# The first x of the front and the styles' parts prepared in the section of the coefficients, with W_in in four pieces over ScalarE's queue

## What was changed

In the section of the coefficients the styles are the first load of SyncE's queue, W_in is loaded in four pieces from ScalarE's queue, each rounded as it lands, and x of the first quad is loaded, rounded and split. VectorE cuts the styles before it multiplies the projection's weights with `ln_g` and `ln_b`. The rows of the first quad's styles are read back from DRAM in this section, into a tile that is zeroed there. The tiles of x and of the style rows move from the front to the program, so that both sections hold them. In the front the loads, the rounding and the split of the first x go, and the waits count one quad less. VectorE's wait for the rows of the layer norm (`consts`) moves from the start of the front to the last quarter of the first quad.

```diff
--- before.py
+++ after.py
@@ -94,28 +94,33 @@
         emb, emb_rest, emb_parts = m.sb("emb", [NB, DI]), m.sb("emb_rest", [NB, 2, DI]), m.sb("emb_parts", [NB, 3, DI], BF16)
         pick = m.sb("pick", [P, 4 * S])
         loaded, later_loaded, ones_ready, wx_ready, fold_ready, dve = (m.sem(n) for n in ("loaded", "later_loaded", "ones_ready", "wx_ready", "fold_ready", "dve"))
-        emb_loaded, emb_step = m.sem("emb_loaded"), m.sem("emb_step")
+        emb_loaded, emb_step, emb_out, emb_in, emb_zeroed, pick_loaded = (m.sem(n) for n in ("emb_loaded", "emb_step", "emb_out", "emb_in", "emb_zeroed", "pick_loaded"))
+        x_high, x_raw, x_low = k["x"]
+        x_loaded, x_rounded = m.sem("x_loaded"), m.sem("x_rounded")
         block = ctx.enter_context(nc.Block())
         win_high, win_raw, win_low = k["win"]
-        win_loaded, win_rounded = m.sem("win_loaded"), m.sem("win_rounded")
+        win_loaded, win_rounded = [m.sem(f"win_loaded{c}") for c in range(KC)], m.sem("win_rounded")
         later = [(k["unfold"][:], d["unfold"]), (k["temb"][:], d["temb"]), (k["ident"][:], d["ident"]), (k["bdt"][:], d["b_dt"]),
                  (k["alog"][:], d["A_log"]), (k["blockdt"][:], d["W_dt"]), (k["head_mask"][:], d["head_mask"]),
                  (k["pick_mask"][:], d["pick_mask"]), (k["conv_w"][:], d["conv_w"]), (k["conv_b"][:], d["conv_b"])]
 
         @block.sync
         def _(sp):
+            sp.dma_start(emb[:], d["style_rows"]).then_inc(emb_loaded, 16)
             for out, src in [(wx[:], d["Wx"]), (lng[:], d["ln_g"]), (lnb[:], d["ln_b"])]:
                 sp.dma_start(out, src).then_inc(loaded, 16)
-            sp.dma_start(win_raw[:], d["Win"][:, :, 0:DI]).then_inc(win_loaded, 16)
-            sp.dma_start(emb[:], d["style_rows"]).then_inc(emb_loaded, 16)
-            sp.dma_start(pick[:], d["pick_batch"]).then_inc(emb_loaded, 16)
+            sp.dma_start(x_raw[:, 0], d["xT"][0]).then_inc(x_loaded, 16)
+            sp.dma_start(pick[:], d["pick_batch"]).then_inc(pick_loaded, 16)
             for out, src in later:
                 sp.dma_start(out, src).then_inc(later_loaded, 16)
             sp.wait_ge(emb_step, 5)
             for part in range(3):
-                sp.dma_start(d["emb_parts"][:, 4 * part:4 * part + 4].rearrange("q b c -> q b c"), emb_parts[:, part]).then_inc(emb_loaded, 16)
+                sp.dma_start(d["emb_parts"][:, 4 * part:4 * part + 4].rearrange("q b c -> q b c"), emb_parts[:, part]).then_inc(emb_out, 16)
+            sp.wait_ge(emb_out, 16 * 3)
+            sp.wait_ge(emb_zeroed, 1)
+            sp.dma_start(k["emb"][0:12, 0], d["emb_parts"][0]).then_inc(emb_in, 16)
             sp.wait_ge(later_loaded, 16 * len(later))
-            sp.wait_ge(emb_loaded, 16 * 5)
+            sp.wait_ge(emb_in, 16)
 
         @block.tensor
         def _(pe):
@@ -133,11 +138,8 @@
             dv.wait_ge(wx_ready, 1)
             for i, value in enumerate((-0.5, 0.5, -1.0, 1.0)):
                 nc.vector.memset(k["powers"][:, i:i + 1], value).then_inc(dve, 1)
-            dv.wait_ge(loaded, 16 * 3)
-            nc.vector.tensor_tensor(k["wxg"][:, :, 0:NP], wx[:], over(lng[:].unsqueeze(2), [P, DC, NP]), ALU.mult).then_inc(wx_ready, 1)
-            nc.vector.tensor_tensor(wxb[:], wx[:], over(lnb[:].unsqueeze(2), [P, DC, NP]), ALU.mult).then_inc(wx_ready, 1)
-            dv.wait_ge(emb_loaded, 16 * 2)
-            nc.vector.tensor_copy(k["pick_batch"][:], pick[:]).then_inc(dve, 1)
+            nc.vector.memset(k["emb"][:], 0.0).then_inc(emb_zeroed, 1)
+            dv.wait_ge(emb_loaded, 16)
             for i in range(3):
                 rest = emb[:] if i == 0 else emb_rest[:, i - 1]
                 reached(dv, emb_step, 2 * i)
@@ -145,17 +147,28 @@
                 if i < 2:
                     dv.wait_ge(emb_step, 2 * i + 1)
                     nc.vector.tensor_tensor(emb_rest[:, i], rest, emb_parts[:, i], ALU.subtract).then_inc(emb_step, 1)
+            dv.wait_ge(loaded, 16 * 3)
+            nc.vector.tensor_tensor(k["wxg"][:, :, 0:NP], wx[:], over(lng[:].unsqueeze(2), [P, DC, NP]), ALU.mult).then_inc(wx_ready, 1)
+            nc.vector.tensor_tensor(wxb[:], wx[:], over(lnb[:].unsqueeze(2), [P, DC, NP]), ALU.mult).then_inc(wx_ready, 1)
+            dv.wait_ge(pick_loaded, 16)
+            nc.vector.tensor_copy(k["pick_batch"][:], pick[:]).then_inc(dve, 1)
             for c in range(KC):
                 dv.wait_ge(win_rounded, c + 1)
                 nc.vector.tensor_tensor(win_low[:, c], win_raw[:, c], win_high[:, c].bitcast(F32), ALU.subtract).then_inc(dve, 1)
+            dv.wait_ge(x_rounded, 1)
+            nc.vector.tensor_tensor(x_low[:, 0], x_raw[:, 0], x_high[:, 0].bitcast(F32), ALU.subtract).then_inc(dve, 1)
             dv.wait_ge(fold_ready, 1)
             nc.vector.tensor_copy(k["fold"][:], fold[:]).then_inc(dve, 1)
 
         @block.scalar
         def _(act):
-            act.wait_ge(win_loaded, 16)
             for c in range(KC):
+                act.dma_start(win_raw[:, c], d["Win"][:, c, 0:DI]).then_inc(win_loaded[c], 16)
+            for c in range(KC):
+                act.wait_ge(win_loaded[c], 16)
                 nc.scalar.activation(win_high[:, c], win_raw[:, c], ACT.Copy).then_inc(win_rounded, 1)
+            act.wait_ge(x_loaded, 16)
+            nc.scalar.activation(x_high[:, 0], x_raw[:, 0], ACT.Copy).then_inc(x_rounded, 1)
 
 
 def front(nc, d, k):
@@ -166,9 +179,8 @@
     with ExitStack() as ctx:
         m = Memory(nc, ctx, "fr_")
         win = (k["win"][0], k["win"][2])
-        x_high = m.sb("x_high", [P, 2, KC, 4 * S], F32R)
-        x_raw, x_low = m.twice("x_raw", "x_low", [P, 2, KC, 4 * S])
-        emb = m.sb("emb", [P, 2, DI], BF16)
+        x_high, x_raw, x_low = k["x"]
+        emb = k["emb"]
         conv = m.sb("conv", [P, 2, 4, S])
         xc = m.sb("xc", [P, 2, DC, 4 * S])
         xn = m.sb("xn", [P, 4, DI])
@@ -222,9 +234,6 @@
 
         @block.sync
         def _(sp):
-            sp.dma_start(x_raw[:, 0], d["xT"][0]).then_inc(x_loaded[0], 16)
-            sp.wait_ge(s["zeroed"], 1)
-            sp.dma_start(emb[0:12, 0], d["emb_parts"][0]).then_inc(emb_loaded[0], 16)
             for i, name in enumerate(("ln_g_row", "ln_b_row")):
                 sp.dma_start(rows[:, i], over(d[name], [P, DI])).then_inc(s["consts"], 16)
 
@@ -257,8 +266,8 @@
 
                 n = DC * q + c
                 if c == 0:
-                    pe.wait_ge(emb_loaded[par], 8 * q + 16 if par == 0 else 8 * q + 8)
-                    pe.wait_ge(s["x_split"], q + 1)
+                    reached(pe, emb_loaded[par], 8 * q if par == 0 else 8 * q + 8)
+                    reached(pe, s["x_split"], q)
 
                 reached(pe, s["conv_ready"], n - 1 if c < 2 else n - 4 if c == 2 else n - 2)
                 out = xr_ps[c % 3][:].rearrange("p b t -> p (b t)")
@@ -306,10 +315,8 @@
 
         @block.vector
         def _(dv):
-            nc.vector.memset(emb[:], 0.0).then_inc(s["zeroed"], 1)
             nc.vector.memset(stats[:], 0.0).then_inc(s["zeroed"], 1)
-            dv.wait_ge(s["zeroed"], 2)
-            dv.wait_ge(s["consts"], 32)
+            dv.wait_ge(s["zeroed"], 1)
 
             def taps(n, c):
                 dv.wait_ge(s["tap_ready"], n + 1)
@@ -343,7 +350,7 @@
 
             def split_x(q, p):
 
-                dv.wait_ge(s["x_rounded"], q + 1)
+                dv.wait_ge(s["x_rounded"], q)
                 nc.vector.tensor_tensor(x_low[:, p], x_raw[:, p], x_high[:, p].bitcast(F32), ALU.subtract).then_inc(s["x_split"], 1)
 
             def slot(q, par, b, j):
@@ -351,6 +358,8 @@
                 if is_main(q):
                     for c in (2 * b, 2 * b + 1):
                         taps(DC * q + c, c)
+                if isinstance(q, int) and q == 0 and b == 3:
+                    dv.wait_ge(s["consts"], 32)
                 if lagged(q, par, b, 1):
                     moment(*lagged(q, par, b, 1))
                     centre(*lagged(q, par, b, 1))
@@ -363,7 +372,6 @@
                     nc.vector.tensor_copy(k["proj"][:, bass.ds(older[0], 4)], proj_ps[:, 0:4 * NP].rearrange("p (b c) -> p b c", c=NP)).then_inc(s["proj_taken"], 1)
                 if b == 2 and not (isinstance(q, int) and q >= NQ - 1):
                     split_x(q + 1, 1 - par)
-            split_x(0, 0)
             steps(dv, slot)
 
         @block.scalar
@@ -395,7 +403,7 @@
 
             def round_x(q, p):
 
-                act.wait_ge(x_loaded[p], 8 * q + 16 if isinstance(p, int) and p == 0 else 8 * q + 8)
+                act.wait_ge(x_loaded[p], 8 * q if p == 0 else 8 * q + 8)
                 nc.scalar.activation(x_high[:, p], x_raw[:, p], ACT.Copy).then_inc(s["x_rounded"], 1)
 
             def take_projection(quad):
@@ -443,7 +451,6 @@
                 if b == 3 and lagged(q, par, 0, 4):
                     keep_stats(*lagged(q, par, 0, 4))
 
-            round_x(0, 0)
             steps(act, slot)
 
         @block.gpsimd
@@ -1781,6 +1788,8 @@
```

(2 more changed lines are left out.)

## The program it belongs to

```python
xr, gate = jnp.split(x @ W_in.T, 2, axis=-1)
xr = xr + t_emb[:, None, :]                      # t_emb: the styles, (64, 1024)
xc = silu(causal_conv4(xr, W_conv) + b_conv)
xn = layernorm(xc) * ln_g + ln_b
Bm, Cm, dt = jnp.split(xn @ W_xproj.T, 3, axis=-1)
# then the scan over S, gate, W_out, residual, and the attention layer
```

## Where the time went without the edit

| | us |
|---|---|
| time, median of 3 runs | 3791.94 (3787.96 to 3793.8) |
| the profiled execution: its time, its span | 3789.0, 3787.4 |
| TensorE busy over the span | 3527.4 (93%) |
| VectorE busy | 2867.5 (76%) |
| ScalarE busy | 1434.5 (38%) |
| GpSimd busy | 1620.9 (43%) |

### Profiler output for the unedited kernel

One profiled execution on the slowest core, in us unless ns is written; L12 is line 12 of the kernel. 1 busy time (PEld: TensorE's weight loads), 2 busy tenths in 40 slices (PEclk: granted clock), 3 DMA queues, 4 the chain that ended last, 5 costly groups with the idle time before them and its releaser, 6 DMA issues. The chain is left out here.

```text
span 3787.4 us, 63995 instructions
## 1 busy us (share of the span) xinstructions
PE 3527.4 (93%) x21992; PEld 2199.5 (58%) x21992; DVE 2867.5 (76%) x3425; ACT 1434.5 (38%) x3671; POOL 1620.9 (43%) x1323
## 2 busy tenths in 40 slices
PE   6999994599999999999998999979999999999997
PEld 5767763333333333333334788867777777777776
DVE  6898886699999999999997655546555565555654
ACT  3887875111111111111111112235555555555554
POOL 0888887266566666666663300012222222221221
PEclk9999996699999999999998999989999999999999
DMA  2454545578888888888886676633233232232321
GB/s 97 174 187 169 182 172 219 110 183 191 187 187 201 187 187 190 186 187 202 185 189 244 210 255 249 239 107 103 84 89 102 88 103 81 90 102 88 101 67 55
DMA packets 296204, 589.85 MB, mean 156 GB/s; under 512 B 62208, under 2 KB 111984, under 8 KB 278128
## 3 DMA queue, kind: packets, MB, share of 16 engines
q1 hardware_dynamic: 243312, 487.05, 47.1%
q10 hardware_dynamic: 47616, 83.91, 7.3%
q0 software_dynamic: 5120, 16.78, 1.1%
HBM read 399.88 MB, written 187.70 MB: 155 GB/s over the span
## 5 line engine op out<-in xcount | busy, mean ns | idle before, releaser
L923 DVE CUSTOM_DVE_ANT_0 sc_state<-sc_state,sc_bx_ps,sc_kc 128x1024 f32<-128x1024 f32 x1016 | 1285.1, 1340 | 8.6 <-PE sc_bx_ps L852 7.3
L880 PE MATMUL sc_y_ps<-sc_state,sc_c_cols 128*32 128x512 f32 x4088 | 545.5, 606 | 1.8 <-POOL sc_c_cols L822 1.8
L852 PEld LDWEIGHTS sc_bx_ps<-sc_x_rows,sc_b_rows 48*128 48x128 bf16 x2048 | 98.1, 92 | 649.3 <-DVE sc_state L923 386.7
L852 PE MATMUL sc_bx_ps<-sc_x_rows,sc_b_rows 48*128 48x512 bf16 x2048 | 400.3, 388 | 35.2 <-POOL sc_b_rows L814 32.1
L955 ACT ACTIVATE sc_gate<-sc_gate_ps 128x512 f32<-128x512 f32 x128 | 76.7, 599 | 935.7 <-issue 855.7
L1555 ACT ACTIVATE at_probs<-at_scores,at_less 128x128 f32<-128x128 f32 x1024 | 363.5, 402 | 83.1 <-DVE at_less L1666 83.1
L319 DVE SCALAR_TENSOR_TENSOR fr_conv<-fr_xr_ps,conv_w,fr_conv 128x508 f32<-128x508 f32 (+2 forms) x384 | 283.7, 742 | 56.8 <-ACT fr_conv L375 46.9
L1299 POOL TENSOR_TENSOR scales<-scales,at_x 128x512 f32<-128x512 f32 x64 | 81.2, 1269 | 501.5 <-DVE scales L1686 501.5
L814 POOL TENSOR_TENSOR sc_b_rows<-sc_b_rows,sc_mask 112x1024 bf16<-112x1024 bf16 x128 | 271.0, 2139 | 54.2 <-DMA sc_b_rows<-bparts 54.1
L1290 POOL TENSOR_TENSOR at_norm<-at_var,powers 128x1 f32<-128x1 f32 x64 | 41.5, 648 | 552.1 <-DVE at_var L1638 551.8
L1555 ACT ACTIVATION_READ_ACCUMULATOR at_probs<-at_scores,at_less 128x1 f32 x1024 | 247.7, 242 | 0.0
(11 more groups left out here) (270 smaller groups left out, 7510.1 us busy)
## 6 DMA issues: line engine op xcount, KB each, us to landing
sc_x_rows<-xparts SPq DMA_DIRECT2D x384, 256.0 KB, 7.5
xparts<-fr_parts SPq DMA_DIRECT2D x384, 128.0 KB, 1.7
xn<-fr_xn SPq DMA_DIRECT2D x64, 512.0 KB, 2.6
sc_dx<-xn SPq DMA_DIRECT2D x256, 128.0 KB, 9.0
gate<-sc_gate ACTq DMA_DIRECT2D x128, 256.0 KB, 6.2
y<-sc_y ACTq DMA_DIRECT2D x256, 128.0 KB, 4.4
me_y<-y SPq DMA_DIRECT2D x32, 1024.0 KB, 9.3
me_gate<-gate SPq DMA_DIRECT2D x64, 512.0 KB, 7.1
```

The source lines that it names most:

```text
L852: mm = pe.matmul(bx_ps[g][:, dh * 512:(dh + 1) * 512], b_rows[rows, par, g, t], x_rows[rows, par, g, t * 512:(t + 1) * 512], start=True, s ...
L880: mm = pe.matmul(y_ps[t // 4][rows, :], c_cols[:, at_par, g, t], state[:, t % 2, g, dh * 512:(dh + 1) * 512], start=t % 4 == 0, stop=t % 4 ...
L923: op = nc.vector._custom_dve(bass.dve_ops.TENSOR_ADD_SAT, out=state[:, t % 2, g], in0=over(zero[:], [P, DI]) if n % NTB == 0 and t == 0 el ...
```

## Expected

Only the prologue was taken to bound the kernel: first product near 17.8 us instead of 35.2, 17.4 us less, later work keeping its length. So 3792 - 17.5 = 3774.5 us, range 3768 to 3781.

## Timing with the edit

The kernel needs nearly the same time, 0.35% less.

The changed kernel takes 3775.0 us (median of 7 runs, 3771.62 to 3779.35), the kernel before 3787.96 us over its 7 runs beside them (3785.85 to 3793.8). The ratio is 0.9965, with a 95% interval of 0.9954 to 0.9976: faster by 0.35%, that is 13.3 us, between 9 and 17 us. The forecast time, 3774.5 us, was met, but the saving behind it was forecast as 17.5 us from a first median of 3791.94 us.

A forecast was written before the change was run, and what follows sets the result against it.

The forecast's parts named there:

- the saving behind it: Whole kernel: first product of the front 17.4 us earlier, so 17.5 us off a time of 3792 us.
- the start of the front bounds the kernel here: Prologue: nothing else bounds the kernel where the change acts, as TensorE does no front product until the first x is split.
- later work follows at its length: After the front's first product: later work is relative to this start and keeps its length, giving 3792 - 17.5 us.
- x's way and the wait for the layer norm's rows made up the path of 13.1 us: Section's end to first product, 13.1 us: x is asked for, rounded and split; the split also waits for layer norm rows.
- the section would end near 17.3 us: Section of the coefficients: ends near 17.3 us, set by the fold; first product about 0.5 us later, near 17.8.
- the styles' landing at about 4 us: Start of the section: styles here at about 4 us, their 4.6 us of casts and subtractions ending near 8.6.
- the fold's start near 10: Fold's products in the section: start near 10 us, take 7.0 us as before, end at about 17.
- x would land near 12 us: x's load in the section: lands near 12 us at W_in's pace, rounded by about 14, split by about 16.5.
- The style rows, forecast for 16.5 us: Section of the coefficients: the way of the style parts through DRAM ends near 16.5 us.
- the first group of products might run at full pace: Start of the front: the first group of products may run at full pace, worth up to 1 us.
- The strongest case for a slower kernel: Shifted start moves low-clock stretches: one more 95 us slice at six tenths costs some 30 us, about 3805 us; slower 0.03.

## Afterwards

### Why the time came near the prediction, and why its steps did not

The main cause of the gain: preparation of the front's first product left the way between two sections. In the kernel before, x of the first quad (four batches) was loaded, rounded and split only behind the section of the coefficients, the program's first block, and the first product of the front, the next block, came 13.14 us after that section's end, at 35.19 us. In the changed kernel it comes 0.32 us after the end, at 21.77 us, and the end itself hardly moved (22.05 to 21.45 us). These 13.4 us agree with the timed gain of 13.3 us (ratio 0.9965, interval 0.9954 to 0.9976, that is 9 to 17 us).

x is about half of it. With x alone moved in the kernel before, the first product came 7.24 us earlier. The other 6.18 us are the rest of the change: 2.87 us, as the rows of the styles are read back inside the section and no longer behind it, and 3.31 us, as the section that holds x's split ends earlier (21.45 instead of 24.76 us). For the second part the order on VectorE counts: with the styles cut late again in the changed kernel, the first product came 4.23 us later.

| kernel | section ends, us | first product, us | between | ratio to before |
|---|---|---|---|---|
| before | 22.05 | 35.19 | 13.14 | 1 |
| before, only the wait for the layer norm's rows moved | 22.67 | 32.20 | 9.53 | one run, 3794.02 us |
| before, only x moved | 24.76 | 27.95 | 3.19 | 0.9981 (0.9971 to 0.9990) |
| changed, x back in the front | 19.01 | 28.42 | 9.41 | 0.9984 (0.9975 to 0.9992) |
| changed, styles cut late on VectorE | 25.68 | 26.00 | 0.32 | one run, 3784.66 us |
| changed, W_in in one load | 21.92 | 22.24 | 0.32 | one run, 3780.91 us |
| changed | 21.45 | 21.77 | 0.32 | 0.9965 (0.9954 to 0.9976) |
| changed, pick matrix cast later on VectorE | 18.98 | 19.30 | 0.32 | one run, 3779.29 us |

The pick matrix is the other factor of the product that adds the style rows; VectorE casts it. Point by point:

- That the start of the front bounds the kernel here was right; that later work follows at its length fits the times, within their width. The changed kernel, the kernel before with x alone moved, and the changed kernel with x put back had their first product earlier by 13.4, 7.2 and 6.8 us, and took 13.3, 7.2 and 6.1 us less (the ratios, times 3788, 3792 and 3793 us), each to within some 4 us. In the one traced execution of each, the way from the first product of the front to the first of the next block (projections) took 612.7 us before and 615.1 us after, so 2.3 us were lost there in this pair; whether the change or the execution made them was not tested.
- That x's way and the wait for the layer norm's rows made up the path of 13.1 us was right. With x alone moved the first product came 7.24 us earlier; with x alone put back into the changed kernel, 6.65 us later. With the wait for the rows alone moved, the path was 3.6 us shorter. Behind these two the style rows come next: with x alone moved, they held the first product back to 3.19 us behind the section's end.
- That the section would end near 17.3 us, set by the fold's products (TensorE folding `ln_g` and `ln_b` into the projection), was wrong; this is the step that failed. It ended at 21.45 us, set by VectorE, 4.2 us later. The prediction put the styles' landing at about 4 us and the fold's start near 10. In the kernel before the styles had taken 8.9 us to land, behind W_in; no row of it showed 4 us. They began to be cut at 6.64 us, and the fold started at 12.35 and ended at 19.38: some 2.3 us of the miss. The other 1.8 us are VectorE's: the sum followed TensorE alone and did not add up VectorE's chain in its order: 4.6 us of cutting, the weights, a wait of 1.9 us for the pick matrix, 4.6 us of W_in's splits, 2.3 us of x's, and the copy. With the pick matrix cast behind the splits the first product came at 19.30 us, and only then did the fold's products come last, by 0.1 us.
- That x would land near 12 us was a slip in the sum: at the pace it names, 2 MB in 8.4 us, 3 MB take 12.6 us and land near 13.5, counted from the first issue at 0.9. x landed at 13.4 us and was split from 19.00 on, behind W_in's splits. The style rows, forecast for 16.5 us, were back near 18.9 (asked for at 17.25, and SyncE waited 1.3 us for them). Neither set the end.
- That the styles would land early because they were asked for first was too short a thought: W_in's pieces were asked for at the same time on ScalarE's queue. With W_in in one load instead, asked for 2.2 us behind the styles on the same queue, the styles landed after 3.7 us instead of 5.7 (5.0 to 5.7 in the kernels with the pieces). The first product still came 0.47 us later, so the pieces over a second queue are worth 0.5 us at most, not clear of what single executions differ by. The Trainium skill ("DMA: Bandwidth & Descriptors", section "Issuing engines are not separate DMA queues") says that transfers from different engines' queues run on the same 16 DMA engines and interleave, and that a second issuing engine saves only the time of issuing; these traces agree: the styles took 5.7 us beside W_in's pieces on the other queue and 3.7 us ahead of W_in on their own.
- What the new order on VectorE buys is room for x's split: with the styles cut late the first product came 4.23 us later.
- That the first group of products might run at full pace, for up to 1 us more, which the sum hardly counted, did not come true. It took 5.34 us (21.77 to 27.11 us), against 4.25 us before (35.19 to 39.44), and cost 1.1 us.
- The strongest case for a slower kernel, a slice more at a lower granted clock, did not come: the slices at six tenths are the same two.

The time was met by luck, and the saving was not met: 17.5 us were forecast and 13.3 measured. The forecast began from a median of 3791.94 us over three runs, and the kernel before gave 3787.96 us over the seven beside the changed kernel. The 4.2 us of too much saving and the 4.0 us of too high a start nearly cancelled. Medians of the same kernel move by that much from one set of runs to the next: the kernel before later gave 3793.41 us over 17 runs and 3792.46 us over 14.

### What to carry to other kernels

Where a program is a row of sections, read the time between the last instruction of one section and the first of the engine that bounds the next. Loads and preparation for the second section that depend on nothing in the first can move into the first, while its own loads are on their way. They are not free there: with x's work out of it the section ended at 19.01 us, with it at 21.45. So add up the chain of every engine in its order, waits included. An engine whose program waits for a late small load (here VectorE for the pick matrix, 1.9 us) holds back the ready work behind that wait. And a small load that is asked for first does not land early by that alone, if large loads are asked for at the same time on another queue: the styles took 3.7 us with W_in asked for 2.2 us later, and 5.0 to 5.7 us with W_in's pieces asked for beside them.

### What the runs showed of the hardware

The first products of the front are slow in every one of these kernels, however short TensorE's pause ahead of them was. In the changed kernel the second set of four took 1.71 us from its start to that of the third, the same set of the next group 0.93 us:

```profile
23.86 1.91 PE L277 MATMUL fr_xr_ps<-x_high,win_low 128*128 128x512 f32 x4
...
25.57 1.71 PE L277 MATMUL fr_xr_ps<-x_low,win_high 128*128 128x512 f32 x4
...
28.27 1.09 PE L277 MATMUL fr_xr_ps<-x_high,win_low 128*128 128x512 f32 x4
...
29.20 1.07 PE L277 MATMUL fr_xr_ps<-x_low,win_high 128*128 128x512 f32 x4
```

The first group took 4.25 us after 23.0 us of pause (before), 5.34 us after 2.4 us (changed), and 5.47 us after 0.6 us, right behind the fold's products (pick matrix cast later); a later group takes 3.0 us. The load of the DMA engines does not order these lengths: it was 4.92 us at a DMA share of 0.86 over the first 6 us (W_in in one load), and 4.95 us at 0.12 (x back in the front). The granted clock reads 1.00 over the slow group and over the next, in the windows of the changed kernel (length, then busy time and instructions of TensorE, its weight loads, VectorE, ScalarE and GpSimd; then granted clock, share of the DMA engines, GB/s):

```profile
21.70:27.10 5.40, 5.33 (x13) 3.96 (x13) 0.09 (x1) 0.00 (x0) 0.00 (x0) 1.00 0.82 267
27.10:33.10 6.00, 6.00 (x27) 4.55 (x26) 4.14 (x6) 3.48 (x4) 0.00 (x0) 1.00 0.27 113
```

So the record of the clock, at its level of 2.4 GHz in both, does not show the difference. The slow set's 1.71 us are 428 ns for each product, the next group's 0.93 us 232 ns. The Trainium skill ("TensorE: Matmul & The Clock Gate", section "Wait — 56ns, not 53.3ns?") gives 426.7 ns from start to start for a matmul of 512 columns at 1.2 GHz. By that the slow set's pace fits the lower level, against the granted clock on record. Which of the two holds, and what decides how long the first products stay slow, was not tested.
